# Vision tower on one core: pixel rows loaded onto both partition groups by DMA, halves stored as pairs of pixels

## The edit

Each pixel row is loaded twice. The second load goes to partitions 64 to 111, into a view of the buffer that begins 8 words earlier, so that its pixels 8 to 15 lie at the addresses of pixels 0 to 7 on the lower partitions. `join_x` and its semaphore are gone, and `high_x` waits for six DMAs. In `x_h` and `x_l` the innermost index is now one of a pair of pixels, then the patch, then the pair; the weights that a matmul loads are every second element of a row.

```diff
--- before.py
+++ after.py
@@ -64,6 +64,7 @@
     UN = 4
     BANK = 512
     TRIALS = 3
+    PX = 2
     ROUNDS = 8
     assert N % 2 == 0 and K % (P * LO // 32) == 0 and B % UN == 0 and 2 * B == P and HALF <= P
 
@@ -82,8 +83,10 @@
 
         resid = sb("resid", [P, 2 * B, E])
         arena = sb("arena", [P, UN * SLOTS * 2 * E])
-        patches = [arena[:, p * N * PATCH:(p + 1) * N * PATCH].rearrange("p (t j) -> p t j", j=PATCH)
-                   for p in range(2)]
+        SPAN = N * PATCH + JH
+        shifted = [[arena[:, p * SPAN + back:p * SPAN + back + N * PATCH].rearrange("p (t j) -> p t j", j=PATCH)
+                    for back in (JH, 0)] for p in range(2)]
+        patches = [shifted[p][0] for p in range(2)]
         row = [arena[:, s * FH:(s + 1) * FH] for s in range(6)]
         gathered = [arena[:, g * SLOTS * 2 * E:(g + 1) * SLOTS * 2 * E].bitcast(F16)
                     .rearrange("p (s e) -> p s e", s=SLOTS) for g in range(UN)]
@@ -109,7 +112,7 @@
         wq_b = sb("wq_b", [P, 3 * E], F16)
 
         work = sb("work", [P, 4 * N * JH], F16)
-        x_h, x_l = (work[:, k * 2 * N * JH:(k + 1) * 2 * N * JH].rearrange("p (u j t) -> p u j t", u=2, j=JH)
+        x_h, x_l = (work[:, k * 2 * N * JH:(k + 1) * 2 * N * JH].rearrange("p (u j t w) -> p u j t w", u=2, j=JH // PX, w=PX)
                     for k in range(2))
         wp_a = sb("wp_a", [P, E])
         wp_b = sb("wp_b", [EB + 1, E])
@@ -226,7 +229,6 @@
         wq_landed = sem("wq_landed")
         weights_in = sem("weights_in")
         x_in = [sem(f"x_in{p}") for p in range(2)]
-        x_ready = sem("x_ready")
         embed_done = sem("embed_done")
         ln_stats = [sem(f"ln{k}_stats") for k in range(3)]
         ln_mv = [sem(f"ln{k}_mv") for k in range(3)]
@@ -317,6 +319,7 @@
         stored = [sem(f"stored{p}") for p in range(2)]
 
         N_WTOK, N_WQ, N_WEIGHTS = 3, 4, 10
+        N_X = 2 * C_IN
         LAG1 = 6
         LAG2 = 4
 
@@ -342,6 +345,14 @@
 
             if not isinstance(value, int) or value > 0:
                 eng.wait_ge(s, value)
+
+        def by_pixels(rows):
+
+            return rows.rearrange("p t (j w) -> p j t w", w=PX)
+
+        def pixel(tile, p, j, half):
+
+            return tile[0:KX, p, j // PX, half, j % PX]
 
         def image(m):
 
@@ -381,8 +392,10 @@
                 at_least(sp, x_l_ready, n - 1)
                 for c in range(C_IN):
                     src = x[bass.ds(n, 1), c, :, :].rearrange("b (g k) w -> k (b g) w", k=PATCH)
-                    dst = patches[p][c * PATCH:(c + 1) * PATCH, :, :].rearrange("k (g t) j -> k g (t j)", g=G)
-                    sp.dma_start(dst, src).then_inc(x_in[p], 16)
+                    for half, base in enumerate((0, ODD)):
+                        dst = shifted[p][half][base + c * PATCH:base + (c + 1) * PATCH, :, :].rearrange(
+                            "k (g t) j -> k g (t j)", g=G)
+                        sp.dma_start(dst, src).then_inc(x_in[p], 16)
 
             sp.wait_ge(pads_set, 1)
             load_x(0, 0)
@@ -474,8 +487,8 @@
                 pool.wait_ge(x_h_ready, n + 1)
 
                 at_least(pool, embed_done, n - 1)
-                pool.tensor_tensor(x_l[0:KX, p, :, :], patches[p][0:KX, :, 0:JH].rearrange("p t j -> p j t"),
-                                   x_h[0:KX, p, :, :],
+                pool.tensor_tensor(x_l[0:KX, p, :, :, :], by_pixels(patches[p][0:KX, :, 0:JH]),
+                                   x_h[0:KX, p, :, :, :],
                                    ALU.subtract).then_inc(x_l_ready, 1)
 
             def step1(n, p, i, on):
@@ -519,17 +532,11 @@
                 nc.scalar.activation(sd[0:HALF, k, :], mv[0:HALF, k, :, 1], ACT.Sqrt,
                                      bias=eps[0:HALF, k:k + 1]).then_inc(ln_sd[k], 1)
 
-            def join_x(n, p):
-
-                act.wait_ge(x_in[p], 16 * C_IN * (n // 2 + 1) if isinstance(n, int) else (n - p) * (8 * C_IN) + 16 * C_IN)
-                nc.scalar.activation(patches[p][ODD:KX, :, 0:JH], patches[p][0:ROWS, :, JH:PATCH],
-                                     ACT.Copy).then_inc(x_ready, 1)
-
             def high_x(n, p):
-                act.wait_ge(x_ready, n + 1)
+                act.wait_ge(x_in[p], 16 * N_X * (n // 2 + 1) if isinstance(n, int) else (n - p) * (8 * N_X) + 16 * N_X)
 
                 at_least(act, embed_done, n - 1)
-                nc.scalar.activation(x_h[0:KX, p, :, :], patches[p][0:KX, :, 0:JH].rearrange("p t j -> p j t"),
+                nc.scalar.activation(x_h[0:KX, p, :, :, :], by_pixels(patches[p][0:KX, :, 0:JH]),
                                      ACT.Copy).then_inc(x_h_ready, 1)
 
             def high_tokens(bank, ready):
@@ -617,8 +624,6 @@
                     attention_roots(n - 5)
                 if on(4):
                     copy_hnT(n - 4)
-                if on(0):
-                    join_x(n, p)
                 if p == 1 and on(3):
                     high_tab(i - 1)
 
@@ -1131,9 +1136,9 @@
                 o = ps[0:HALF, EMB[p], h * E:(h + 1) * E]
                 half = slice(h * HALF, (h + 1) * HALF)
                 for j in range(JH):
-                    nc.tensor.matmul(o, x_h[0:KX, p, j, half], wtok_h[0:KX, j, :], start=(j == 0), stop=False)
-                    nc.tensor.matmul(o, x_h[0:KX, p, j, half], wtok_l[0:KX, j, :], start=False, stop=False)
-                    last = nc.tensor.matmul(o, x_l[0:KX, p, j, half], wtok_h[0:KX, j, :], start=False,
+                    nc.tensor.matmul(o, pixel(x_h, p, j, half), wtok_h[0:KX, j, :], start=(j == 0), stop=False)
+                    nc.tensor.matmul(o, pixel(x_h, p, j, half), wtok_l[0:KX, j, :], start=False, stop=False)
+                    last = nc.tensor.matmul(o, pixel(x_l, p, j, half), wtok_h[0:KX, j, :], start=False,
                                             stop=(j == JH - 1))
                 if h == 1:
                     last.then_inc(embed_done, 1)
```

## The program it belongs to

```python
def _L0_tok_ref(x, w_proj, b_proj, ln_gamma, ln_beta):
    B, C, H, W = x.shape
    ph, pw = (H // PATCH, W // PATCH)                      # PATCH = 16
    p = x.reshape(B, C, ph, PATCH, pw, PATCH)
    p = jnp.transpose(p, (0, 2, 4, 1, 3, 5)).reshape(B, ph * pw, PATCH_DIM)
    h = jnp.einsum('bnd,de->bne', p, w_proj) + b_proj
    return _layernorm(h, ln_gamma, ln_beta)
...
h = _L0_tok_ref(x, ...)
h = h + _L0_attn_ref(_layernorm(h, axis=-1), ...)
h = h + _L0_ffn_ref(_layernorm(h, axis=-1), ...)
```

## Baseline

| | |
|---|---|
| median of 3 runs | 1554.13 us (1552.33 to 1554.69) |
| profiled execution | 1553.26 us, span 1551.4 us |
| busy in the span | DVE 83%, PE 78%, PEld 72%, ACT 60%, POOL 50% |
| 300 to 400 us (first stage) | DVE 91.46 us, PE 78.43 us, ACT 68.56 us, POOL 43.87 us; granted clock 0.88 |
| 1050 to 1400 us (third stage) | PE 345.32 of 350 us; granted clock 1.00 |
| `low_x` on POOL (L477) | 64 times, mean 3934 ns |
| `high_x` on ACT (L532) | 64 times, mean 2857 ns |

### Its profile

The page is one execution under the profiler, slowest core; times in us unless marked ns, Lnnn a source line. Parts: engine busy times, 40 slices in busy tenths (PEclk is TensorE's granted clock), DMA queues, the critical chain, the costliest instruction groups (busy, mean ns, idle before and its releaser), DMA issues.

```text
span 1551.4 us, 40293 instructions
## 1 busy us (share of the span) xinstructions
PE 1217.7 (78%) x13280; PEld 1121.9 (72%) x13280; DVE 1282.1 (83%) x3693; ACT 930.4 (60%) x2389; POOL 779.3 (50%) x630
## 2 busy tenths in 40 slices
PE   3777877878787887778787741139999999999998
PEld 3676777767676776767676621139999999999998
DVE  2799999999999999999999758877887777777884
ACT  5666776766666776766666424215555555555555
POOL 3644444444444444444444100037777777777774
PEclk9899898989888899989899755559999999999999
DMA  8442434334242433334241000025555655555554
GB/s 109 63 71 39 68 48 62 54 58 58 46 69 39 64 52 62 54 56 60 46 67 26 12 1 0 0 68 167 166 169 167 169 168 168 167 169 166 166 169 121
DMA packets 105910, 135.23 MB, mean 87 GB/s; under 512 B 24490, under 2 KB 87348, under 8 KB 105876
## 3 DMA queue, kind: packets, MB, share of 16 engines
q1 hardware_dynamic: 81300, 59.27, 23.8%
q0 software_dynamic: 24576, 75.52, 16.8%
HBM read 120.39 MB, written 14.35 MB: 87 GB/s over the span
## 4 chain that ended last, share of the span: by engine, by line
issue 43%; DVE 18%; POOL 15%; ACT 12%; DMA 6%; PE 4%; DVEq 1%; ACTq 0%; POOLq 0%; SPq 0%
POOL arena L503 14%; DMA arena<-ffn_table,index 6%; ACT arena L525 3%; ACT work L532 3%; DVE hn L741 2%; DVE stats L718 2%; DVE arena L922 2%; DVE tab_rows L838 2%; ACT hnT_bh L539 2%; ACT hnT_ah L539 1%; DVE sqsk L757 1%; ACT sd L519 1%; DVE vq L754 1%; DVE mv L726 1%; DVE index L1052 1%
## 5 line engine op out<-in xcount | busy, mean ns | idle before, releaser
L503 POOL DMA_INDIRECT arena<-ffn_table,index x384 | 390.7, 1018 | 268.9 <-DVE index L1052 160.5
L477 POOL TENSOR_TENSOR work<-arena,work 112x1568 f16<-112x1568 f32 x64 | 251.8, 3934 | 348.4 <-ACT work L532 348.4
L1134 PE MATMUL ps<-wtok_h,work 112*98 112x192 f16 x1024 | 276.5, 270 | 27.1 <-POOL work L477 23.1
L1135 PE MATMUL ps<-wtok_l,work 112*98 112x192 f16 x1024 | 272.8, 266 | 0.0
L1136 PE MATMUL ps<-wtok_h,work 112*98 112x192 f16 x1024 | 271.6, 265 | 0.0
L741 DVE TENSOR_SCALAR hn<-resid,mv,rs 98x192 f32 (+1 forms) x128 | 242.7, 1936 | 0.0
L677 ACT ACTIVATE work<-ps 128x392 f16<-128x392 f32 x192 | 95.5, 497 | 198.0 <-PE ps L1157 125.2
L1344 PE MATMUL ps<-arena,work 128*98 128x192 f16 x768 | 189.8, 247 | 2.4 <-DVE work L1076 1.1
L1345 PE MATMUL ps<-arena,work 128*98 128x192 f16 x768 | 188.9, 246 | 0.0
L1346 PE MATMUL ps<-arena,work 128*98 128x192 f16 x768 | 188.9, 246 | 0.0
L532 ACT ACTIVATE work<-arena 112x1568 f16<-112x1568 f32 x64 | 182.8, 2857 | 3.2
(11 more groups left out here) (214 smaller groups left out, 3900.6 us busy)
## 6 DMA issues: line engine op xcount, KB each, us to landing
arena<-in_x_dram SPq DMA_DIRECT2D x192, 196.0 KB, 4.9
out_dram<-final SPq DMA_DIRECT2D x64, 147.0 KB
arena<-ffn_table,index POOLq DMA_INDIRECT x384
ffn_table<-tab_rows SPq DMA_DIRECT2D x32, 144.0 KB, 1.9
wm_in<-in_L_ffn_w_mfc_dram SPq DMA_DIRECT2D x32, 72.0 KB, 2.0
wf_a<-in_L_ffn_w_proj_dram SPq DMA_DIRECT2D x32, 48.0 KB, 1.9
wf_b<-in_L_ffn_w_proj_dram SPq DMA_DIRECT2D x32, 24.0 KB, 2.0
lo_T<-in_L_tok_w_proj_dram SPq DMA_DIRECT2D x2, 288.0 KB
```

The lines of the kernel that those rows point to most:

```text
L477: pool.tensor_tensor(x_l[0:KX, p, :, :], patches[p][0:KX, :, 0:JH].rearrange("p t j -> p j t"), x_h[0:KX, p, :, :], ALU.subtract).then_inc ...
L503: pool.indirect_dma_start(gathered[g][:, s, :], None, table, bass.IndirectOffsetOnAxis(index[g % 2][:, s:s + 1], 0)).then_inc(rows_in[g], 16)
L1134: nc.tensor.matmul(o, x_h[0:KX, p, j, half], wtok_h[0:KX, j, :], start=(j == 0), stop=False)
L1135: nc.tensor.matmul(o, x_h[0:KX, p, j, half], wtok_l[0:KX, j, :], start=False, stop=False)
```

## Measured

Change in run time: -6.4%.

The kernel after takes 1456.03 us (median of 4 runs, 1449.03 to 1457.88) against 1553.51 us before in the same comparison: ratio 0.9364, 95% interval 0.9332 to 0.9397, or 97 us less. The span of its profiled execution is 1456.0 us.

A forecast was written before the change was run, and what follows sets the result against it. VectorE, held by GpSimd's subtraction, was taken to bound the first stage; hn ending 2.4 us earlier less 0.6 us given back leaves 1.8 us an image, 108 us over 60 images, so 1554 - 104 = 1450 us, between 1395 and 1515 us.

The forecast's parts named there:

- VectorE's hn: First stage: the 3.93 us hn pair is held by GpSimd's subtraction and would end some 2.4 us earlier an image.
- ScalarE's narrowing pass (float32 pixels to the high half) goes from 2.85 to 1.9 us: First stage, ScalarE: reading pairs of neighbouring words gains 0.95 us, besides the 1.50 us of the removed copy.
- GpSimd's subtraction stays at 3.93 us: First stage, GpSimd: the subtraction of x_h keeps its length but starts 2.45 us earlier.
- TensorE's ring of matmuls: First stage: project, embed and qkv, TensorE 78% busy with little slack, give back 0.6 us an image.
- Doubled DMA fits: First stage, x loads: queue time rises from about 4.7 to about 9 us an image, fitting in 11.6 us.
- The rival: First stage: pairs slow TensorE's weight loads or double GpSimd's subtraction, net 1.5 us an image lost, about 1645 us; slower 0.08.

## Review

### Why the prediction was right, and where it was right by luck

The prediction was 1450 us, and the kernel takes 1456 us; 11.6 us an image was forecast and 11.55 us measured. The main cause of the measured outcome is the pair layout, which shortened ScalarE's narrowing pass from 2.86 to 1.54 us and GpSimd's subtraction from 3.93 to 3.17 us: with it alone, the copy on ScalarE and the single loads left in place, the kernel took 1449.75 us. The exchange of the copy for a second load, alone, gave 35 us, and on top of the layout it gave nothing that can be measured (1456.03 against 1449.75 us, their intervals overlapping).

Point by point:

- **VectorE's hn (the layer norm's normalised tokens, two instructions an image) is held by GpSimd's subtraction of the high half from the pixels.** Right. The prediction read it from two ends 0.4 us apart, 339.67 and 339.25 us. With the subtraction cut to a quarter, hn fell from 3.93 to 1.13 us and the time by 167 us. In all traces hn ends about 0.4 us behind the subtraction when it starts inside it. The Trainium skill, page SBUF — State Buffer, section Who interferes with whom, states this as a port pair shared by VectorE and GpSimd: when VectorE works in a two-port mode, the second to issue fully blocks. These traces agree that hn, issued second, is held (3.16 of the 3.17 us in the kernel after); no run here shows the mode that VectorE was in, or the ports.
- **ScalarE's narrowing pass (float32 pixels to the high half) goes from 2.85 to 1.9 us.** Right in kind, the gain put too small: it measured 1.53 us, as long as the copy of as many elements a partition (1.50 us).
- **GpSimd's subtraction stays at 3.93 us.** Wrong: it measured 3.17 us. The prediction left this term at nothing and saw only that the pair layout might cost GpSimd something. By the hold above, these 0.77 us are nearly all on the path: 0.77 x 64 = 49 us at most. How the 104 us of the layout divide between this and ScalarE's 1.32 us was not measured apart. The Trainium skill, page GPSIMD Engine Reference, section Performance pitfalls for Q7 kernels, gives a cost an element half as high again for reads whose innermost step is over 8 bytes; its table is of kernels written for GpSimd's cores. The step was 64 bytes and is now 4 within a pair; the trace agrees in direction, but the old form cost 24% more than the new (3.93 against 3.17 us), not 50%.
- **TensorE's ring of matmuls (project, embed, qkv) takes back 0.6 us an image.** Wrong for this change. With the second load left out after two images, and nothing else changed, an image took 9.95 us, with TensorE at a granted clock of 1.00. The engines had given 3.5 us an image, not 1.8: nearly all of the copy's 1.50, the narrowing pass's 1.32 and the subtraction's 0.77 us, 3.59 us in sum. With the pair layout alone, the copy left in place, something was given back: 2.09 us were taken off, and an image, read from the starts of the subtractions between 120 and 740 us, took 11.93 instead of 13.45 us, 1.5 us less, at a granted clock of 0.85. What took the rest there wasn't tested.
- **Doubled DMA fits, near 80% busy.** This is the step that failed, and the dearest one. The queue was 101% busy, a load landed in 9.8 us instead of 4.9, and the narrowing pass waited for it, 21.2 us in 26 images. Without the repeated second load the kernel took 1346.65 us, so DMA costs 109 us of the 207 us that the rest of the change is worth. The forecast doubled the bytes and kept the rate. Before, the queue moved 54 GB/s at 35.3% busy, 153 GB/s of busy time; after, 118.5 GB/s at 101.4%, 117 GB/s of busy time. At 1.35 MB an image (1.20 MB of x, the rest for the table of the third stage) 153 GB/s would be 8.8 us and 117 GB/s is 11.5 us, so a queue without a pause has just the measured pace.
- **The rival, that the pairs cost TensorE's weight loads time or double the subtraction, 1645 us.** It didn't happen: the subtraction got shorter, and a weight load of the embedding has a mean of 138 ns after and 139 ns before.

So two errors of about 100 us each, the engines' gain put too low and the DMA taken as free, cancelled in the sum. The range held the time, but for a next version the forecast would have pointed to the wrong resource.

What the removed copy is worth depends on what replaces it: without any DMA price it is 81 us in the old layout, all patches of a pixel side by side (1553.5 to 1472.2), and 103 us with pairs (1449.8 to 1346.7); the second load takes 47 and 109 us of that back. In the old layout the engines were slow enough to hide more of the transfer: with two loads the queue was 92% busy there. The 103 us are more than the copy's own 1.50 us over 64 images, 96 us. With the copy gone from the kernel with pairs, the granted clock of the first stage rose from 0.85 to 1.00 and an embedding matmul took 249 instead of 280 ns, so part of the 103 us may have come by TensorE; how much wasn't measured apart.

One thing stays open: why the rate fell from 153 to 117 GB/s of busy time. With both loads of each row at the old addresses of the single load, the same bytes an image went at 120 GB/s with the queue 98.8% busy, and the kernel took 1433.24 us, 23 us less. The addresses therefore have a part, and single loads show it too: 153 GB/s of busy time at the old addresses, even at 10.7 us an image (the kernel with a quarter of the subtraction), but 143 GB/s at the new ones at 12.1 us an image (old layout, no copy, single loads). The larger part, whether it comes from the number of transfers in flight or from the second group of partitions, wasn't tried apart.

### What to carry to other kernels

When a transfer is to replace an engine's copy, work out the queue's time with the new bytes at a rate that is seen under load, not with the rate seen in short bursts, and compare it with the pace that the engines will have after the change, not with today's. Before shortening a pass, look whether an instruction on the bounding engine ends a constant time behind another engine's: then that other engine's instruction may be on the path for nearly all its length (2.80 us cut from it gave 2.7 us an image here), and a better order of elements for it counts.

### What the runs showed of the hardware

- Moving 1568 elements a partition from a step of 64 bytes to pairs of neighbouring words, with the patch outside them, cut ScalarE's pass from 2.86 to 1.54 us and GpSimd's from 3.93 to 3.17 us. Stepping the weights of a float16 matmul by two elements changed nothing: 138 ns a load with either order, at granted clocks of 0.89 before and 0.91 after from 300 to 600 us.
- The queue with the 896-byte rows, each loaded once to partitions 0 to 47, moved 152 to 153 GB/s of busy time at three paces: 13.4 us an image (57 GB/s at 37%, before), 11.9 us (63 at 41%, pairs alone) and 10.7 us (70 at 46%, a quarter of the subtraction). When the buffers began 32 bytes (even images) or 64 bytes (odd images) above the old addresses, it was 143 GB/s at 12.1 us an image (64 at 44.5%, old layout with one load) and 133 GB/s at 9.95 us (76 at 57%, pairs with one load), so the pace alone doesn't explain the loss. With six transfers an image instead of three it was 116 GB/s of busy time (117 at 101%), and 122 (120 at 98.8%) with all of them at the old addresses.
- VectorE's hn, two instructions of 98 x 192 elements, takes 1.13 us beside a subtraction of 1.14 us and 1.4 to 1.7 us beside one of 3.17 us that began up to 1.9 us earlier, and 3.93 us beside one that begins just ahead of it.
